# A fused adapter, attention and expert block: no zero-tile products in the prologue, weights loaded in three pieces, softplus by Exp and Ln, and new orders of work

**Profile.** The page is one execution under the profiler, slowest core; times in us unless marked ns, Lnnn a source line. Parts: engine busy times, 40 slices in busy tenths (PEclk is TensorE's granted clock), DMA queues, the critical chain, the costliest instruction groups (busy, mean ns, idle before and its releaser), DMA issues.

```text
span 81.1 us, 2081 instructions; the slowest of 8 cores (79.5 to 81.1 us)
## 1 busy us (share of the span) xinstructions
PE 72.4 (89%) x707; PEld 55.4 (68%) x707; DVE 53.1 (66%) x224; ACT 45.7 (56%) x139; POOL 38.2 (47%) x55
## 2 busy tenths in 40 slices
PE   4999899989999998998994599999999993999980
PEld 1334656455757446567893489999989992999970
DVE  4196442954569879869567945607958999864560
ACT  0513512196679999996930106279882661995500
POOL 7000042440888200009808917993398995461500
PEclk9999995555599999999999855599999999999999
DMA  1979999999999920000000000000000000010001
GB/s 18 264 139 270 294 320 348 311 332 350 336 329 336 338 109 4 0 0 0 8 0 4 0 0 0 8 0 0 0 0 8 0 0 0 0 43 2 0 8 32
DMA packets 2770, 8.53 MB, mean 105 GB/s; under 512 B 440, under 2 KB 1152, under 8 KB 2504
## 3 DMA queue, kind: packets, MB, share of 16 engines
q1 hardware_dynamic: 2532, 8.07, 31.8%
q10 hardware_dynamic: 228, 0.33, 1.5%
HBM read 8.27 MB, written 0.13 MB: 104 GB/s over the span
## 4 chain that ended last, share of the span: by engine, by line
PE 60%; DVE 12%; ACT 10%; DMA 10%; issue 4%; SPq 1%; DVEq 0%; ACTq 0%
DMA mat_sb<-in_mats 10%; ACT probs L454 6%; PE bank L812 4%; PE bank L813 4%; PE bank L814 4%; PE bank L843 4%; PE bank L845 4%; PE bank L844 4%; PE bank L696 3%; PE bank L775 3%; ACT pT_high L460 3%; DVE pT_low L1197 2%; PE bank L782 2%; PE bank L689 2%; PE bank L712 2%
## 5 line engine op out<-in xcount | busy, mean ns | idle before, releaser
L494 ACT ACTIVATE hide<-bank,vec_sb 128x128 f32<-128x128 f32 x64 | 17.6, 386 | 6.8 <-PE bank L814 6.7
L322 POOL TENSOR_TENSOR rstd<-mv,neghalf 128x1 f32<-128x1 f32 x8 | 4.8, 606 | 19.0 <-DVE mv L1145 19.0
L812 PE MATMUL bank<-hT,w_sb 128*128 128x128 bf16 x64 | 13.6, 242 | 0.0
L813 PE MATMUL bank<-hT,w_low 128*128 128x128 bf16 x64 | 13.4, 240 | 0.0
L814 PE MATMUL bank<-hT_low,w_sb 128*128 128x128 bf16 x64 | 13.4, 237 | 0.0
L338 POOL TENSOR_TENSOR hide_low<-hide 128x512 bf16<-128x512 f32 x8 | 9.4, 1173 | 6.1 <-ACT hide L494 4.0
L843 PE MATMUL bank<-w_sb,hide 128*128 128x128 bf16 x64 | 11.7, 219 | 0.0
L845 PE MATMUL bank<-w_sb,hide_low 128*128 128x128 bf16 x64 | 11.7, 219 | 0.0
L844 PE MATMUL bank<-w_low,hide 128*128 128x128 bf16 x64 | 11.6, 217 | 0.0
L454 ACT ACTIVATE probs<-negs,negmax 128x128 f32<-128x128 f32 x32 | 10.1, 390 | 0.1
L572 PE MATMUL bank<-idle 128*128 128x512 bf16 x26 | 8.6, 493 | 1.2 <-DVE idle L970 1.2
(11 more groups left out here) (202 smaller groups left out, 168.8 us busy)
## 6 DMA issues: line engine op xcount, KB each, us to landing
w_sb<-in_experts SPq DMA_DIRECT2D x8, 512.0 KB, 18.2
bias_sb<-in_bias SPq DMA_DIRECT2D x2, 1024.0 KB, 12.5
mat_sb<-in_mats SPq DMA_DIRECT2D x1, 608.0 KB, 7.8
mat_sb<-in_mats SPq DMA_DIRECT2D x1, 516.0 KB, 14.5
sml_sb<-in_smls SPq DMA_DIRECT2D x1, 254.2 KB
mat_sb<-in_mats ACTq DMA_DIRECT2D x1, 240.0 KB, 3.5
x_sb<-in_xT SPq DMA_DIRECT2D x1, 128.0 KB, 4.3
out<-acc SPq DMA_DIRECT2D x2, 64.0 KB, 2.2
```

The lines of the kernel that those rows point to most:

```text
L494: ins = act.activation(hide[:, slot, col], up_bank(n)[:, col], ACT.Relu, bias=vec("exp_b1", e * FC + c, 1))
L812: pe.matmul(bank[:, col], high(w_sb[:, e, col]), high(hT[:, b, :]), start=True, stop=False)
L813: pe.matmul(bank[:, col], w1_low[:, e, col], high(hT[:, b, :]), start=False, stop=False)
```

**Starting point.**

| | before |
|---|---|
| time, median of 3 runs | 83.19 us (82.74 to 84.99) |
| the profiled execution's own time | 82.94 us |
| its span on the slowest core | 81.1 us (the cores: 79.5 to 81.1) |
| TensorE busy | 72.4 us, 89% |
| VectorE busy | 53.1 us, 66% |
| ScalarE busy | 45.7 us, 56% |
| GpSimd busy | 38.2 us, 47% |
| chain that ended last | PE 60%, DVE 12%, ACT 10%, DMA 10%, issue 4% |

**Reference program.**

```python
x = rotate(x, theta, phi)                                # pairs of columns turned by an angle of each sequence
# adapter, chosen by domain_id
h = gelu(x @ down_W.T + down_b)
h = where(valid, h @ expert_W[id].T + expert_b[id], h) + domain_emb[id]
x = layernorm(h @ up_W.T + up_b + x) * ln_gamma + ln_beta
# attention block, modulated by a time embedding
scale, shift = split(silu(sin_emb(t)) @ W_ada + b_ada)
x = ln(x) * (1 + scale) + shift
q, k, v = x @ Wq + bq, x @ Wk + bk, x @ Wv + bv          # 16 heads of 8
p = softmax(where(mask, -inf, q k^T / sqrt(8) + attention_bias))
x = x + (p v) @ Wo + bo
x = x + gelu2((ln(x) * g2 + beta2) @ W1 + b1) @ W2 + b2    # D = 128, F = 512
# style and mixture
h = instance_norm(ln(x) * ln_g + ln_b)
hyp = relu(subj_emb[id] @ hyp_w1 + hyp_b1) @ hyp_w2 + hyp_b2
gamma, beta = split(relu(hyp @ sty_w1 + sty_b1) @ sty_w2 + sty_b2)
h = h * (softplus(gamma) + 1e-8) + beta
gates = top 2 of softmax(h @ router_w), renormalised
out = x + sum over 8 experts: gate_e * (relu(h @ w1_e + b1_e) @ w2_e + b2_e)
```

**Change tried.** The zero-tile products in the prologue are taken out (26 products); four stand between attention's second sequence and the experts. The weights that were loaded in one piece after the first are loaded in three, in another order, and the first expert's weights come between the attention biases of the two sequences. The style network's second and third layers and its output go from the prologue into attention. Softplus, which had a table of its own, is max(x, 0) + ln(1 + exp(-|x|)), by Abs, Relu, Exp and Ln from the table set that also serves attention's exponentials; the plain exponential set is loaded after step 5 of attention. The lists of the four compute engines have new orders; GpSimd makes the low parts of six halves of expert weights ahead of the third layer norm's root, where it made two before.

```diff
-MID, LATE = MAT["hyp_w2"][0], MAT["W1"][0]
+ADA_AT, QKV_AT, STY_AT, LATE = MAT["W_ada"][0], MAT["Wq"][0], MAT["Wo"][0], MAT["W1"][0]
...
-            sp.dma_start(mat_sb[:, MID:LATE], mats[:, MID:LATE]).then_inc(s_mid, 16)
+            sp.dma_start(mat_sb[:, ADA_AT:QKV_AT], mats[:, ADA_AT:QKV_AT]).then_inc(s_ada, 16)
+            sp.dma_start(mask_sb[:, :], mask).then_inc(s_mask, 16)
+            sp.dma_start(mat_sb[:, QKV_AT:STY_AT], mats[:, QKV_AT:STY_AT]).then_inc(s_qkv, 16)
+            sp.dma_start(mat_sb[:, STY_AT:LATE], mats[:, STY_AT:LATE]).then_inc(s_sty, 16)
             sp.dma_start(sml_sb[:, SML_LATE:], smls[:, SML_LATE:]).then_inc(s_sml_late, 16)
-            sp.dma_start(mask_sb[:, :], mask).then_inc(s_mask, 16)
-            for b in range(NB):
-                sp.dma_start(bias_sb[:, b, :, :], bias[b]).then_inc(s_bias[b], 16)
+            sp.dma_start(bias_sb[:, 0, :, :], bias[0]).then_inc(s_bias[0], 16)
+            sp.dma_start(w_sb[:, 0, :], experts[0]).then_inc(s_w[0], 16)
+            sp.dma_start(bias_sb[:, 1, :, :], bias[1]).then_inc(s_bias[1], 16)
+            for e in range(1, 3):
+                sp.dma_start(w_sb[:, e, :], experts[e]).then_inc(s_w[e], 16)
             sp.dma_start(mat_sb[:, LATE:], mats[:, LATE:]).then_inc(s_late, 16)
-            for e in range(E):
+            for e in range(3, E):
                 sp.dma_start(w_sb[:, e, :], experts[e]).then_inc(s_w[e], 16)
...
@@ GpSimd's list
             weights1_low(0)
-            biases()
+            weights1_low(1)
             weights2_low(0)
-            inverse_root(2, 0)
-            weights2_low(1)
-            weights1_low(1)
-            weights2_low(2)
-            inverse_root(3, 0)
             weights1_low(2)
             weights1_low(3)
+            weights1_low(4)
+            inverse_root(2, 0)
+            weights1_low(5)
+            weights2_low(1)
+            inverse_root(3, 0)
...
@@ ScalarE
+            def style_values():
                 act.wait_ge(p_sty, 5)
+                act.activation(soft[:, 0, :], STY[:, 64:64 + NB], ACT.Abs, bias=vec("sty_g")).then_inc(p_soft, 1)
+                act.activation(soft[:, 1, :], STY[:, 64:64 + NB], ACT.Relu, bias=vec("sty_g")).then_inc(p_style, 1)
                 act.activation(style_b[:, :], STY[:, 80:80 + NB], ACT.Identity, bias=vec("sty_b")).then_inc(p_style, 1)
...
+                act.activation(rows_sb[:, :], PAIR, ACT.Copy).then_inc(p_style, 1)
+
+            def style_exp():
+                act.wait_ge(p_soft, 1)
+                act.activation(soft[:, 2, :], soft[:, 0, :], ACT.Exp, scale=-1.0).then_inc(p_soft, 1)
+
+            def style_log():
+                act.wait_ge(p_soft, 2)
+                act.activation(soft[:, 3, :], soft[:, 2, :], ACT.Ln, bias=1.0).then_inc(p_soft, 1)
...
             adapter_hidden(0)
+            style_first_out()
             adapter_hidden(1)
-            style_first_out()
-            style_second_out()
-            style_third_out()
-            tables("softplus")
-            style_softplus()
-            rows_out()
-            tables("exp_and_others")
+            tables("natural_log_exp_and_others")
             queries(0, 0)
             queries(0, 1)
+            style_second_out()
             queries(0, 2)
-            style_shift()
             queries(0, 3)
-            queries(1, 0)
+            values(0)
             exps(0)
+            style_third_out()
             exps(1)
-            queries(1, 1)
-            values(0)
             turned_high(0)
-            queries(1, 2)
             exps(2)
+            style_values()
             turned_high(1)
             exps(3)
             turned_high(2)
+            queries(1, 0)
+            turned_high(3)
+            style_exp()
...
             exps(4)
+            context_turned(0)
+            style_log()
             exps(5)
-            queries(1, 3)
-            context_turned(0)
+            tables("exp_and_others")
             turned_high(4)
+            ff_in(0)
             exps(6)
...
@@ TensorE's list
-            pe.wait_ge(p_idle, 1)
-            filler(P[3][:, :], 1)
-            filler(P[3][:, :], 17)
             subject()
-            filler(P[3][:, :], 5)
+            adapter_chosen()
             adapter_bias()
-            adapter_chosen()
-            embedding_products()
+            adapter_turn(0)
             adapter_down(0)
             adapter_up()
-            style_first()
-            adapter_turn(0)
             adapter_down(1)
             adapter_out(0)
+            embedding_products()
+            style_first()
             adapter_turn(1)
+            style_second()
             adapter_out(1)
-            style_second()
-            row_products()
-            style_third()
-            style_products()
-            filler(P[3][:, :], 3)
             turn_normed(0)
...
             turn_style(0)
+            pe.wait_ge(p_idle, 1)
+            pe.wait_ge(s_max, STEPS * 2)
+            filler(P[0][:, :], 1)
             context(7)
-            ff_bias(1)
+            filler(P[0][:, :], 3)
             turn_context(1)
...
@@ VectorE
+            def style_gain():
+                dve.wait_ge(p_style, 3)
+                dve.wait_ge(p_soft, 3)
+                dve.scalar_tensor_tensor(gain[:, :], soft[:, 1, :], IN_EPS, soft[:, 3, :], ALU.add, ALU.add).then_inc(p_gain, 1)
...
             mixture_in(1)
             mixture_low(1)
-            gated_sum(3)
+            gated_sum(2)
             logits(1)
-            hidden_low(5)
-            gated_sum(4)
             route(1, 0)
-            hidden_low(7)
+            logit_max(1)
             route(1, 1)
             route(1, 2)
+            gated_sum(3)
             route(1, 3)
...
             route_gates(1)
+            hidden_low(5)
+            gated_sum(4)
+            hidden_low(7)
+            gated_sum(5)
             hidden_low(9)
```

More of the change, by code:

```diff
@@ L125, in build @@
         sty = [sb(f"sty{n}", [128, NB]) for n in range(4)]
-        soft, style_b, style_g, style_n = [sb(n, [128, NB]) for n in ("soft", "style_b", "style_g", "style_n")]
+        soft = sb("soft", [128, 4, NB])
+        gain, style_b, style_g, style_n = [sb(n, [128, NB]) for n in ("gain", "style_b", "style_g", "style_n")]
         hid = sb("hid", [NB * BLOCK, S])
@@ L210, in ff_bank @@
             return P[2 if b == 0 and part == 1 else 7][:, part * 256:part * 256 + 256]
-        s_vec, s_x, s_early, s_sml, s_mid, s_sml_late, s_mask, s_late, s_out = [
-            sem(n) for n in ("s_vec", "s_x", "s_early", "s_sml", "s_mid", "s_sml_late", "s_mask", "s_late", "s_out")]
+        s_vec, s_x, s_early, s_sml, s_ada, s_qkv, s_sty, s_sml_late, s_mask, s_late, s_out = [
+            sem(n) for n in ("s_vec", "s_x", "s_early", "s_sml", "s_ada", "s_qkv", "s_sty", "s_sml_late", "s_mask", "s_late",
+                              "s_out")]
         s_bias = [sem(f"s_bias{b}") for b in range(NB)]
@@ L225, in build @@
             sem(n) for n in ("p_ebias", "p_wsel", "p_wsel0", "p_wsel_sb", "p_wcomb", "p_wcomb_sb")]
-        p_sty, p_sty_sb, p_style, p_gg, p_ada, p_ada_sb, p_bq, p_g2h, p_gsq, p_pair, p_rows, p_parts, p_bias = [
-            sem(n) for n in ("p_sty", "p_sty_sb", "p_style", "p_gg", "p_ada", "p_ada_sb", "p_bq", "p_g2h", "p_gsq", "p_pair",
-                             "p_rows", "p_parts", "p_bias")]
+        p_sty, p_sty_sb, p_style, p_soft, p_gain, p_gg, p_ada, p_ada_sb, p_bq, p_g2h, p_gsq, p_parts, p_bias = [
+            sem(n) for n in ("p_sty", "p_sty_sb", "p_style", "p_soft", "p_gain", "p_gg", "p_ada", "p_ada_sb", "p_bq", "p_g2h", "p_gsq",
+                             "p_parts", "p_bias")]
         s_dn, s_hid, s_z1 = sem("s_dn"), sem("s_hid"), sem("s_z1")
@@ L340, in _ @@
             constants()
+            identity()
             masked()
             inverse_root(0, 0)
+            inverse_root(1, 0)
             inverse_root(0, 1)
-            inverse_root(1, 0)
-            identity()
+            biases()
             inverse_root(1, 1)
             weights1_low(0)
-            biases()
+            weights1_low(1)
             weights2_low(0)
-            inverse_root(2, 0)
-            weights2_low(1)
-            weights1_low(1)
-            weights2_low(2)
-            inverse_root(3, 0)
             weights1_low(2)
             weights1_low(3)
+            weights1_low(4)
[3 more added lines that the diff above has]
+            inverse_root(3, 0)
+            weights1_low(6)
+            weights2_low(2)
             inverse_root(4, 0)
+            weights1_low(7)
+            inverse_root(2, 1)
+            hidden_low(0)
             weights2_low(3)
[L359 to L364, removed]
             hidden_low(2)
             inverse_root(3, 1)
+            weights2_low(4)
+            inverse_root(4, 1)
             hidden_low(4)
-            weights1_low(7)
-            inverse_root(4, 1)
             hidden_low(6)
@@ L499, in _ @@
             sines()
+            time_sines()
```

(197 more changed lines are left out.)

43 lines of the change are left out of this document (15 added, 28 removed).

**Forecast.** A serial chain of small products and VectorE steps, with TensorE's queue, was to bound the prologue, then ScalarE attention. Savings of 1.3 + 1.2 + 0.8 + 0.8, about 4 us, gave 79.1 us, range 76.2 to 82.8 us.

**Outcome.** Run time went down by 6.5%.

The changed kernel took 77.87 us, median of four runs (77.19 to 79.07), against 83.14 us before; the ratio is 0.9354, with a 95% interval of 0.9265 to 0.9443. That is 6.5% faster, 1.2 us under the forecast of 79.1 us and within its range. Ratios here leave out disturbed runs; medians do not.

What follows compares the result with a forecast made beforehand.

Steps and rivals of the forecast that it cites:

- prologue and attention: Prologue and attention together: 1.0 to 1.5 us less net, entered in the sum as 1.3 us.
- a shorter serial stretch before the experts: Serial stretch from 42 to 48 us, before the experts: a little shorter by its order, 0.8 us less.
- the clock before the first expert product and behind it: Half-speed stretch of some 5 us before the experts: four zero-tile products recover about 2 us, less 0.8 us cost.
- the stall in the middle of the experts: TensorE's 1.5 us idle between 66 and 72 us: partly lifted by GpSimd's and VectorE's new order, 0.8 us less.
- The prologue: Prologue, products ahead in TensorE's queue gone: adapter some 1.5 us earlier, first transpose some 3.5 us earlier.
- The time given back in attention: Attention, ScalarE the limit: small activations and one table load between the exponentials put back about 2.5 us.
- The way to the other side: Start to well into attention: clock stays at 0.50 without early zero tiles, 84.9 us; slower by over 2%: chance 0.11.

**Why the prediction was right, and where its sum was not.**

The forecast was 79.1 us, the time 77.87 us against 83.14 us before. Two causes made the outcome, of nearly the same size. The larger is the order of TensorE's list in the prologue: the first attention tile is transposed 0.05 us after it is ready, at 14.15 us in place of 18.71 us, and the experts' input is ready 3.1 us earlier. The other is TensorE's clock at the start of the experts, worth 2.6 us.

On the slowest cores the last weighted sum starts 5.67 us earlier. Set beside the terms of the forecast this is:

| | forecast | measured |
|---|---|---|
| prologue and attention, to the first gated product of the feed-forward part | 1.3 | 2.95 |
| a shorter serial stretch before the experts, to the mixture input | 0.8 | 0.13 |
| the clock before the first expert product and behind it | 1.2 | 2.6 |
| the stall in the middle of the experts | 0.8 | none |

The direction and the two causes were right. That the sum came near is in part luck: two terms were put at half of what they measured or less, and two came to almost nothing.

**The prologue: right in kind, short by 1 us.** The forecast had the first transpose 3.5 us earlier, as the zero tiles and the style network's products were taken out from in front of it; it came 4.56 us earlier. What it missed stood at the head of the list. It had the adapter wait for five zero-tile products; behind them stood the time embedding's products, and these waited for their weights:

```profile
9.51 0.61 PE L644 MATMUL bank<-emb,mat_sb 128*128 128x2 f32 x4 [0.25 <-DMA mat_sb<-in_mats]
```

With the 26 early zero tiles alone taken from the old kernel these products waited 1.50 us instead, and the kernel took 0.7% more time. With the style network put back in the prologue of the new kernel alone the time was 2.4 us over the changed kernel's: the tile, ready at 14.14 us, waited until 17.57 us. With the time embedding's two products put back ahead of the adapter's (weights in one piece) it was again 2.4 us more, as the list waited 1.40 us for weights and the transpose then waited for the tile until 16.41 us. The transpose starts at the later of the two, the tile and its turn in the list; before, both were late (16.88 and 18.71 us). The zero tiles have a smaller share, and only in the new order: put back there they moved the transpose to 16.41 us too, and the time to 78.60 us, 0.7 us more by the medians and 1.0 us by the ratios.

**The time given back in attention: wrong chain.** The forecast let ScalarE give back 2.5 us, for the small activations and the table load among the exponentials, and kept 1.0 to 1.5 us for prologue and attention. ScalarE's last exponentials did give back 3.0 us: they come 0.93 us earlier, after a start 3.97 us earlier. But the experts do not wait for those. Before, ScalarE had 10% of the chain that ended last; in the changed kernel no work of ScalarE is on it:

```profile
PE 73%; DVE 11%; DMA 6%; issue 4%; POOL 2%; ACTq 1%; DVEq 0%
```

The experts wait for the first sequence's feed-forward part, whose steps the new lists put ahead of exponentials that stood in front of them before. ScalarE's timeline before:

```profile
38.08 0.46 ACT L470 ACTIVATE h2T<-bank,half_g 128x128 f32<-128x128 f32 x1
38.44 1.26 ACT L454 ACTIVATE probs<-negs,negmax 128x128 f32<-128x128 f32 x4
39.61 0.64 ACT L475 ACTIVATE up_t<-bank 128x256 f32<-128x256 f32 x2
```

and of the changed kernel:

```profile
34.98 0.46 ACT L479 ACTIVATE h2T<-bank,half_g 128x128 f32<-128x128 f32 x1
35.34 1.27 ACT L463 ACTIVATE probs<-negs,negmax 128x128 f32<-128x128 f32 x4
36.51 0.36 ACT L484 ACTIVATE up_t<-bank 128x256 f32<-128x256 f32 x1
...
37.25 0.38 ACT L484 ACTIVATE up_t<-bank 128x256 f32<-128x256 f32 x1
37.51 1.28 ACT L463 ACTIVATE probs<-negs,negmax 128x128 f32<-128x128 f32 x4
```

Before, the last exponentials (38.44 us) stand ahead of the gate; now they come behind it. Of the 4.56 us at the transpose 3.97 us are left at the first row maxima and 2.95 us at the first gated product, so 1.6 us were given back up to the gate, not 2.5. This reading rests on the two traces; no run undid that order alone.

**The serial stretch before the experts: nothing from its order.** The forecast gave the order 0.8 us. From the gated product to the mixture input the changed kernel takes 6.14 us against 6.27 us. The 0.62 us that it gains from there to the first expert product are clock: the old lists take 1.63 us at half clock and 1.01 us on a core at full clock, and the new ones 1.01 us.

**The clock before the experts: right, and worth twice the forecast.** The forecast took 2 us for a stretch at half clock of some 5 us, less 0.8 us for the four late zero-tile products, 1.2 us in all. Both numbers were off. The stretch was 6.8 us long: the granted clock of the kernel before is 0.50 from 46 to 52 us and 0.81 in the next 2 us. And the four products cost next to nothing: the three that stand in front of the second context's transpose fill a wait of 0.70 us for VectorE, and the transpose starts 0.04 us later. The gain is 0.62 us ahead of the first expert product and 1.97 us behind it. Taking the four out of the new kernel brought the granted clock back to 0.53 and 0.62 from 44 to 48 us on its slowest core, to 0.50 for longer on others, and cost 2.4 us of the median time.

**The stall in the middle of the experts: wrong.** The forecast had 0.8 us of it lifted by GpSimd's earlier low parts and by the router's steps ahead of low parts on VectorE. It stayed, 1.57 us long against 1.49 us, and moved with the rest:

```profile
57.08 3.03 POOL L336 TENSOR_TENSOR w_low<-w_sb 128x512 bf16<-128x512 f32 x3
```

```profile
57.23 0.96 DVE L1275 SCALAR_TENSOR_TENSOR tied<-lead,vec_sb 128x64 f32<-128x64 f32 x1
58.23 0.96 DVE L1279 SCALAR_TENSOR_TENSOR ahead<-lead,tied 128x64 f32<-128x64 f32 x1
...
60.71 0.94 DVE L1316 TENSOR_TENSOR hide_low<-hide 128x512 bf16<-128x512 f32 x1
```

```profile
61.76 0.22 PE L839 MATMUL bank<-bias_p,pick 72*128 72x128 bf16 x1 [1.57 <-issue]
```

The next down product needs the hidden low part that ends at 61.65 us, and starts 0.11 us later. That low part now stands behind the router's steps, of which two took 0.96 us each, while GpSimd was busy with low parts of weights. The same two steps of the first sequence took 0.22 and 0.23 us, with GpSimd at most on a root. In the kernel before, the second sequence's two show both cases:

```profile
66.94 1.06 DVE L1272 SCALAR_TENSOR_TENSOR tied<-lead,vec_sb 128x64 f32<-128x64 f32 x1
68.03 0.23 DVE L1276 SCALAR_TENSOR_TENSOR ahead<-lead,tied 128x64 f32<-128x64 f32 x1
```

GpSimd made a low part from 66.43 to 67.91 us, beside the first of them, and nothing beside the second. No run took GpSimd's work away from there, so its part in the stall is read from the traces and not shown by a run. From the first expert product to the last weighted sum the old lists at full clock take 28.90 us and the new ones 28.86 us, so the gain of 1.97 us behind the first expert product is all clock.

**The way to the other side**, that TensorE stays slow far into attention without the early zero tiles and the kernel takes 84.9 us, did not come about as a loss. Products did run at half rate up to about 20 us. But in the kernel before, the early zero tiles bought the full rate only for a few microseconds: the adapter's eight selection products took 0.63 us at 8.62 us (1.06 us in the changed kernel), and from 12 to 22 us the granted clock was 0.50; put back in the new kernel they did the same (0.63 us, and 0.50 from 14 to 20 us). The section "What's actually happening" of the Trainium skill's page "TensorE: Matmul & The Clock Gate" has the slow rate as the resting state and activity as what lifts it; the first products of both traces agree: the kernel before took 2.31 us for its first five zero-tile products and 1.25 us for the five at 7.23 us.

**The loads in three pieces** were not in the sum, rightly: with one piece in their place the time was 77.84 us.

**What to carry to other kernels.**

Where an engine works through a fixed list, compare for each tile on the chain the time it is ready with the time its consumer starts, and name everything that stands in between. If two branches meet there, mending one gains no more than the other allows: here either alone left the transpose at 17.57 or 16.41 us, and both together had it at 14.15 us. Four zero-tile products in a wait of TensorE, ahead of full-rate work, were worth 2.4 us; 26 of them in a prologue of small products brought 0.7% in the old order and cost 0.7 to 1.0 us in the new one. So measure them place by place. Read the length of a half-clock stretch from windows: 5 us for 6.8 us was part of the error here. Before you charge an engine's extra work to the end, ask which of its results the end waits for.

**What the runs showed of the hardware.**

The granted clock of the profile does not show the rate at the start of a kernel. In the changed kernel it reads 1.00 from the first microsecond, yet on its chain two mask products of 512 columns took 0.85 us, at the half rate of 1.2 GHz, and six microseconds later one took 0.22 us:

```profile
14.62 0.85 PE bank L689 x2
...
20.61 0.22 PE bank L689
```

The same two products took 1.06 us each way, as busy time, before (at 18.92 us, clock 0.50) and after (at 14.42 us, clock 1.00). So a reading of 0.50 in place of 1.00 cost nothing there.

The clock can fall in one core and not in its neighbours with the same program: in a profiled run of the old order, without the early zero tiles and with the four late ones, seven cores kept 1.000 and one had 0.958 with a half-rate stretch of some 6.8 us, and its span was 81.5 us against 78.7 to 79.7 us. The slowest core sets the time, so a clock that is held in most cores is not yet a gain.

A table load in the stream cost its own length. The page "ScalarE: Activation LUTs" of the Trainium skill (What ACT_TABLE_LOAD costs) gives about 1283 ns for the load and about 2.66 us for a switch with its drain. Here the load is 1283 ns, and the switch in attention took 1.31 us from the end of the exponentials (32.99 us) to the next activation (34.30 us); the measurement decides for this kernel. The same page of the Trainium skill ("Table sets: the hidden batching unit") has exponential and logarithm in one set, and the trace agrees: between the load at 12.93 us and that at 33.01 us Exp and Ln both ran, with none in between.
